# Long convolutions: the input projection and its three taps, in another layout and on other engines

### Which function is being tuned?

```python
res = u @ w_in.T + b_in                      # 128 -> 3 * 128 channels
res = res.transpose(0, 2, 1)
res = _depthwise_conv3(res, conv_w, conv_b)  # three taps a channel, zero-padded by 1 at both ends
res = res.reshape(B, ORDER + 1, D, L)        # ORDER = 2, D = 128, L = 256
x, v = res[:, :-1], res[:, -1]
h = _hyena_filter(L, D, w1, b1, w2, b2, filt_bias, filt_decay)
for n in range(ORDER):
    v = causal_convolution(v, h[n]) * x[:, n]   # written with FFTs of 2 L
return v.transpose(0, 2, 1) @ w_out.T + b_out
```

### What was edited?

The weights with taps, the bias tile and what made them are gone from loading, and so are the repeated taps from the weights that are loaded; GpSimd makes two small tiles instead, a bias per channel and a correction of the two end positions. In the projection phase ScalarE now normalises. TensorE projects once, with the weights as the stationary operand, so channels come out on partitions and a sample's three groups of 128 channels are 3 x 256 columns. ScalarE applies the centre tap with the bias, VectorE adds the two outer taps in place by six operations with shifted columns, and corrects the ends. TensorE turns the result back by six transposes, and ScalarE copies it to g. The loops are written out for all 32 samples.

```diff
             pool.tensor_copy(core.identb[:, :], core.col("ident"))
             pool.tensor_copy(core.ones_row[:, :], core.col("ones")[:, 0:1].broadcast_to([P, F_HID]))
             pool.tensor_copy(core.windows_of[:, :], core.col("windows_of"))
+            taps, b_in, total = core.col("h_taps").rearrange("p (i t) -> p i t", t=3), core.col("h_b_in"), core.h_bias
+            for n, t in enumerate((0, 2)):
+                last = pool.tensor_tensor(core.h_ends[:, :, 1 - n], taps[:, :, t], b_in, ALU.mult)
+            last.then_inc(rows_at, 1)
+            pool.wait_ge(rows_at, 1)
+            pool.tensor_scalar(core.h_ends[:, :, :], core.h_ends[:, :, :], -1.0, None, ALU.mult)
+            pool.tensor_tensor(total[:, :], taps[:, :, 0], taps[:, :, 1], ALU.add).then_inc(rows_at, 1)
+            for n, (other, op) in enumerate(((taps[:, :, 2], ALU.add), (b_in, ALU.mult), (core.col("h_conv_b"), ALU.add))):
+                pool.wait_ge(rows_at, 2 + n)
+                pool.tensor_tensor(total[:, :], total[:, :], other, op).then_inc(rows_at, 1)
             pool.wait_ge(raw_in[2], 16)
-            taps = core.col("taps").rearrange("p (t n) -> p t n", t=3)
             pool.tensor_copy(core.causal[:, :], core.col("causal"))
-            for t in range(3):
-                last = pool.tensor_tensor(core.taps_w[:, t, :], core.col("w_inT"), taps[:, t, :], ALU.mult)
-            last.then_inc(rows_at, 1)
-            b_in, cb = core.col("h_b_in")[0:1, :], core.col("conv_b")[0:1, :]
-            pool.wait_ge(rows_at, 1)
-            for t in range(3):
-                last = pool.tensor_tensor(row[:, t, :], b_in, taps[0:1, t, :], ALU.mult)
-            last.then_inc(rows_at, 1)
-            pool.wait_ge(rows_at, 2)
-            pool.tensor_tensor(row[:, 3, :], row[:, 1, :], cb, ALU.add).then_inc(rows_at, 1)
...
@@ -330,11 +325,6 @@
                                   float(G_DIM) ** -0.5, None, ALU.mult)
                 dve.tensor_copy(core.wo_lat[:, :, :].rearrange("p g n -> p (g n)"), bank(5)[:, 2 * P:2 * P + 2 * C])
 
-            def hyena_bias():
-                dve.wait_ge(bias_ps, 1)
-                for half in range(2):
-                    dve.tensor_copy(core.proj_bias[:, half, :], bank(6 + half)[:, 0:3 * C])
-
             q_chain.body(0)
...
@@ -412,18 +401,6 @@
                     last = pe.matmul(bank(5)[32 * r:32 * r + 32, at:at + C], core.col("wv_upT"),
                                      core.col("wo")[:, i * C:(i + 1) * C], start=True, stop=True)
             last.then_inc(folded, 1)
-
-            pe.wait_ge(rows_ok, 1)
-            pe.wait_ge(rows_at, 3)
-            one, e_first, e_last = (core.col(n)[0:1, 0:P] for n in ("ones", "first", "last"))
-            for half in range(2):
-                out = bank(6 + half)[:, 0:3 * C]
-                pe.matmul(out, one, row[:, 3, :], start=True, stop=False)
-                pe.matmul(out, one, row[:, 0, :], start=False, stop=False)
-                pe.matmul(out, one, row[:, 2, :], start=False, stop=False)
-                edge, r = (e_last, 4) if half == 0 else (e_first, 5)
-                last = pe.matmul(out, edge, row[:, r, :], start=False, stop=True)
-            last.then_inc(bias_ps, 1)
 
...
-        xn = sb("xn", [P, 2, 2, C])
...
         with ExitStack() as ctx2:
+            sb1 = lambda n, shape: ctx2.enter_context(nc.sbuf_tensor("hyena_" + n, shape, F32))
+            xn, xnT, mixed = sb1("xn", [P, 2, 2, C]), sb1("xnT", [P, 2, L]), sb1("mixed", [P, 2, 3, L])
+            taps = core.col("h_taps").rearrange("p (i t) -> p i t", t=3)
+            chain = Chain(sem("taps_chain"), 0)
             block = ctx2.enter_context(nc.Block())
+
+            def projected(s):
+                banks = ps[:, 2 + 2 * (s % 2):4 + 2 * (s % 2), :]
+                return [banks[:, i // 2, (i % 2) * L:(i % 2 + 1) * L] for i in range(3)]
...
 
             @block.gpsimd
             def _(pool):
-
-                pool.memset(xnT[:, :, 0:1], 0.0)
-                pool.memset(xnT[:, :, L + 1:L + 2], 0.0).then_inc(zeroed, 1)
                 for s in range(B):
-                    pool.wait_ge(normed[s % 2], done(s // 2 + 1))
+                    pool.wait_ge(normed, s + 1)
                     x = core.x[:, s].rearrange("p h c -> p (h c)")
                     pool.tensor_tensor(x, x, core.col("h_b_out"), ALU.add)
 
             @block.vector
             def _(dve):
-                prime(dve, normed, p_sb)
-
-                def norm(k, u):
-                    wait_done(dve, xT_ps[u], k)
-                    core.normalise(dve, xn[:, u], k * 2 + u).then_inc(normed[u], 1)
-
-                def step(k, first, left):
-                    for u in range(2):
-                        if left:
-                            norm(k + 1, u)
-                        dve.wait_ge(p_ps[u], done(k + 1))
-                        dve.tensor_tensor(g[:, :, k * 2 + u, :], ps[:, 2 + 2 * u:4 + 2 * u, 0:3 * C],
-                                          core.proj_bias[:, :, :], ALU.add).then_inc(p_sb[u], 1)
-
-                norm(0, 0)
-                norm(0, 1)
-                pipelined(dve, B // 2, step)
+                for s in range(B):
+                    reach(dve, centred, s + 1)
+                    out, marks = mixed[:, s % 2], []
+                    for i, p in enumerate(projected(s)):
+                        marks.append(chain.mark(dve.scalar_tensor_tensor(
+                            out=out[:, i, 0:L - 1], in0=p[:, 1:L], scalar=taps[:, i, 0:1], in1=out[:, i, 0:L - 1],
+                            op0=ALU.mult, op1=ALU.add)))
+                    for i, p in enumerate(projected(s)):
+                        chain.wait(dve, marks[i])
+                        last = chain.mark(dve.scalar_tensor_tensor(
+                            out=out[:, i, 1:L], in0=p[:, 0:L - 1], scalar=taps[:, i, 2:3], in1=out[:, i, 1:L],
+                            op0=ALU.mult, op1=ALU.add))
+                    chain.wait(dve, last)
+                    ends = out[:, :, 0:L:L - 1]
+                    dve.tensor_tensor(ends, ends, core.h_ends[:, :, :], ALU.add).then_inc(tapped, 1)
 
             @block.scalar
             def _(act):
-                act.wait_ge(zeroed, 1)
-                prime(act, xT_sb)
-                with act.Fori(0, B // 2) as k:
-                    for u in range(2):
-                        act.wait_ge(xT_ps[u], done(k + 1))
...
-                        act.activation(xnT[:, u, 1:L + 1], backwards(ps[:, u, 0:L]), ACT.Copy).then_inc(xT_sb[u], 1)
+
+                def norm(s):
+                    reach(act, xT_ps, s - 1)
+                    core.normalise_on(act, xn[:, s % 2], s).then_inc(normed, 1)
+
+                def copy_x(s):
+                    reach(act, xT_ps, s + 1)
+                    reach(act, p_ps, s - 1)
+                    act.activation(xnT[:, s % 2, :], backwards(ps[:, s % 2, 0:L]), ACT.Copy).then_inc(xT_sb, 1)
+
+                def centre(s):
+                    reach(act, p_ps, s + 1)
+                    reach(act, y_ps, s - 1)
+                    for i, p in enumerate(projected(s)):
+                        last = act.activation(mixed[:, s % 2, i, :], p, ACT.Identity, scale=taps[:, i, 1:2],
+                                              bias=core.h_bias[:, i:i + 1])
+                    last.then_inc(centred, 1)
+
+                def keep(s):
+                    reach(act, y_ps, s + 1)
+                    act.activation(g[:, :, s, :], ps[:, 6:8, 0:3 * C], ACT.Copy).then_inc(g_sb, 1)
+
+                for s in range(3):
+                    norm(s)
+                    if s == 0:
+                        copy_x(0)
+                for s in range(B):
+                    if s + 1 < B:
+                        copy_x(s + 1)
+                    centre(s)
+                    if s + 3 < B:
+                        norm(s + 3)
+                    if s:
+                        keep(s - 1)
+                keep(B - 1)
...
             @block.tensor
             def _(pe):
-                prime(pe, xT_ps, p_ps)
-
-                def turn_x(k, u):
-                    pe.wait_ge(normed[u], done(k + 1))
-                    wait_done(pe, xT_sb[u], k)
+                ident = core.col("ident")
+
+                def turn_x(s):
+                    reach(pe, normed, s + 1)
+                    reach(pe, xT_sb, s - 1)
                     for half in range(2):
-                        last = pe.transpose(ps[:, u, half * P:(half + 1) * P], xn[:, u, half, :], core.col("ident"))
-                    last.then_inc(xT_ps[u], 1)
-
-                def step(k, first, left):
-                    for u in range(2):
-                        pe.wait_ge(xT_sb[u], done(k + 1))
-                        wait_done(pe, p_sb[u], k)
-                        for half in range(2):
-                            for t in range(3):
-                                a = (1 - half) * P + 2 - t
```

(95 more changed lines are left out.)

### Where does the old version spend its time?

The page is one execution under the profiler, slowest core; times in us unless marked ns, Lnnn a source line. Parts: engine busy times, 40 slices in busy tenths (PEclk is TensorE's granted clock), DMA queues, the critical chain, the costliest instruction groups (busy, mean ns, idle before and its releaser), DMA issues. The chain is left out here.

```text
span 2059.1 us, 43641 instructions
## 1 busy us (share of the span) xinstructions
PE 1709.0 (83%) x17137; PEld 1153.3 (56%) x17137; DVE 1432.1 (70%) x2996; ACT 1075.5 (52%) x1863; POOL 162.8 (8%) x247
## 2 busy tenths in 40 slices
PE   4899996777776888757777699987978999999698
PEld 2444443455554656635555455446745777777576
DVE  7455554799994888769999433557744778788666
ACT  1788887566654233046665200225853555555387
POOL 2000000000002333300000011440000000000000
PEclk9999999899997999979999899998977999999899
DMA  5000000000000000000011200780000000000011
GB/s 208 2 2 2 2 2 1 0 1 1 1 1 1 1 1 1 1 11 31 31 42 31 92 0 0 273 311 1 0 0 2 3 3 2 3 3 3 2 36 46
DMA packets 60228, 59.35 MB, mean 29 GB/s; under 512 B 1937, under 2 KB 59537, under 8 KB 59665
## 3 DMA queue, kind: packets, MB, share of 16 engines
q1 hardware_dynamic: 60048, 56.82, 8.1%
HBM read 48.03 MB, written 8.78 MB: 28 GB/s over the span
## 5 line engine op out<-in xcount | busy, mean ns | idle before, releaser
L634 ACT ACTIVATE spike_w<-banks 128x1024 f32<-128x1024 f32 x256 | 244.7, 1025 | 44.7 <-PE banks L669 43.6
L1846 ACT ACTIVATE gqa_pr<-banks 128x768 f32<-128x768 f32 x128 | 104.3, 815 | 82.3 <-PE banks L1975 82.2
L1005 PE MATMUL banks<-wguT,fp_xqT 128*128 128x352 f32 x256 | 124.1, 573 | 25.9 <-ACT fp_xqT L944 22.0
L683 PE MATMUL banks<-spike_w,spike_vp 128*32 128x256 f32 x2048 | 137.9, 387 | 3.1 <-ACT spike_w L634 1.4
L1766 DVE TENSOR_REDUCE gqa_nmx<-banks 128x2 f32<-128x256 f32 x128 | 54.1, 423 | 112.7 <-PE banks L1964 109.9
L1405 PE MATMUL banks<-taps_w,hyena_xnT 128*128 128x384 f32 x384 | 131.4, 493 | 0.0
L1596 DVE SCALAR_TENSOR_TENSOR ternary_hl<-banks,ternary_hr 128x512 fp32r<-128x512 f32 x128 | 86.1, 691 | 62.4 <-ACT ternary_hr L1635 62.0
L151 DVE BATCH_NORM_STATS2 st<-x 128x6 f32<-128x128 f32 (+1 forms) x512 | 109.9, 283 | 18.5 <-DMA x<-scratch 10.9
L1780 DVE RECIPROCAL gqa_total<-gqa_total 128x128 f32<-128x128 f32 x128 | 120.0, 942 | 1.7 <-ACT gqa_total L1852 1.7
L1006 PE MATMUL banks<-wguT,fp_xqT 128*128 128x352 f32 x256 | 111.1, 520 | 0.0
L1016 PE MATMUL banks<-weights,fp_hq 128*128 128x128 f32 (+1 forms) x384 | 56.9, 287 | 62.0 <-DVE fp_hq L861 46.3
(11 more groups left out here) (263 smaller groups left out, 4304.9 us busy)
## 6 DMA issues: line engine op xcount, KB each, us to landing
hyena_toep<-filters SPq DMA_DIRECT2D x64, 512.0 KB, 7.9
x<-in_x SPq DMA_DIRECT2D x4, 1024.0 KB, 14.6
scratch<-x SPq DMA_DIRECT2D x16, 256.0 KB, 2.1
x<-scratch SPq DMA_DIRECT2D x16, 256.0 KB, 2.7
out<-x SPq DMA_DIRECT2D x16, 256.0 KB, 2.3
raw_weights<-in_wr SPq DMA_DIRECT2D x1, 2400.0 KB, 17.4
weights<-in_wf SPq DMA_DIRECT2D x1, 1351.5 KB, 7.9
raw_weights<-in_wr SPq DMA_DIRECT2D x1, 1187.5 KB, 12.8
```

What stands on the lines that cost most here:

```text
L634: act.activation(w[:, u % RING, 2 * half:2 * half + 2, :, :].rearrange("p g m n -> p (g m n)"), banks_of(u, half).rearrange("p a n -> p (a ...
L683: last = pe.matmul(outs[32 * g:32 * g + 32, :], vp[:, s % 2, mh, UNITS * g + j, :], w[:, u % RING, g, mh, :], start=(j == 0 and mh == 0), ...
L1005: pe.matmul(gate[:, half, :], xT_half, core.wguT[:, 0:FFN], start=True, stop=True)
L1846: act.activation(pr[:, n % 2, u], Y2, ACT.Exp).then_inc(expd, 1)
```

### How long did it take before?

| what | value |
|---|---|
| time, median of 3 runs | 2058.83 us (2058.77 to 2060.27) |
| profiled execution: its time | 2060.93 us |
| profiled execution: its span | 2059.1 us |
| TensorE matmul busy | 1709.0 us, 83% |
| VectorE busy | 1432.1 us, 70% |
| ScalarE busy | 1075.5 us, 52% |
| GpSimd busy | 162.8 us, 8% |
| mean granted TensorE clock | 0.939 of full speed |
| projection matmuls with taps (L1405) | 384 records, 131.4 us busy, 1163.1 to 1295.7 us |

### Did it help?

Change in run time: -0.69%.

| | before | after |
|---|---|---|
| time, median of 4 runs each | 2059.55 us (2058.77 to 2062.58) | 2045.65 us (2044.61 to 2047.66) |
| ratio, 95% interval | | 0.9931 (0.9914 to 0.9948) |
| span of the profiled execution | 2059.1 us | 2044.5 us |
| matmul busy on TensorE | 1709.0 us | 1649.3 us |
| VectorE busy | 1432.1 us | 1461.3 us |

The account below looks back on a forecast made before the run. The prediction took ScalarE instead of TensorE to limit the projection stage, at 3.65 us a sample. Projection gives 13 us and loading 7 us, together 20 us, so 2038 us, with a range of 2026 to 2050.

Parts of the forecast that it names:

- the sum: Whole kernel: loading gives 7 us and the projection stage 13 us, together 20 us; no other phase was counted.
- The wait for the bias matmuls and the bias copy: Loading: VectorE's 2.89 us wait for the bias matmuls and its 1.02 us of copies both go.
- The relief of VectorE: Loading: GpSimd's long products go, beside which a small VectorE operation took 0.96 us; this may give 3 us more.
- A period of 3.65 us a sample: Projection stage: time per sample after the change, 0.44 us less for each of 32 samples, 14 us before fill and drain.
- ScalarE as the limit: Projection stage: ScalarE's normalisations, copies and centre taps take 3.9 us a sample end to end, 3.4 if neighbours overlap by 0.08.
- The ring over two samples: Projection stage: VectorE 2.8, turn back 0.7, projection 1.4, centre taps 1.75 and handoffs 0.3 give 3.5 us a sample.
- the fill and drain: Projection stage: longer fill and drain take 1 us off the 14 us gain, leaving 13 us.
- The feared way: Projection stage: GpSimd's add and dependent in-place operations stretch VectorE to 4.8 us a sample; stage loses 23 us, 2075 us; slower 0.03.

### Why was the prediction right in its direction and off in its size?

**What was forecast and what came.** 2038 us with a range of 2026 to 2050 was forecast, and 2045.65 us measured: inside the range, with 13.9 us gained where some 20 were expected. The main cause of the measured outcome has three parts. The projection phase got 16.1 us shorter, because TensorE no longer makes every product three times. Loading got 8.9 us shorter, because the weights with taps and the bias tile are no longer made there. The convolution phase behind them got 8.7 us longer, because the Toeplitz tile moved in memory and the transfers that fill it fell from 383 to 348 GB/s. That the time lies inside the range is in part luck: both gains were put too low, by 5 us together, and that hid more than half of a loss that the sum did not hold.

**The step that failed: the sum ended at the projection phase.** The forecast added up loading and projection and took the rest of the kernel as unchanged. The next phase waits for its DMA transfers, and the change took tiles away ahead of the tile that they write and put two buffers behind it: its start went from 256 to 352 bytes past a multiple of 512. With 416 bytes of unused gap ahead of the tile, the changed kernel took 2036.81 us and its convolution phase 89.7 us instead of 97.1, at 384 GB/s. The kernel before with 96 such bytes took 2071.28 us beside 2061.55 us, and its phase 96.2 us instead of 88.4, at 350 GB/s. The Trainium skill's page DMA: Bandwidth & Descriptors, section How a descriptor splits into AXI transactions, says that a descriptor is cut at 256-byte boundaries of the address, and that the bytes fetched ahead of an unaligned start still cost beats of 32 bytes. An estimate by that rule, applied to the tile that is written: a row of 1024 bytes takes 32 beats from an aligned start, and 3 more from one 96 bytes past a boundary, 9%. The measured rates, 383 over 348 GB/s, differ by 10%, so the size agrees. That this is the mechanism is not shown: the page tells it of bytes that are fetched, and the rows that are read start at every multiple of 4 bytes in both kernels.

**Loading, 7 us forecast, 8.9 measured.** The wait for the bias matmuls and the bias copy, which both go, were read right, 3.9 us. The relief of VectorE from running beside GpSimd's long products was put at 3 us and came to 5 us, as the forecast saw one stretched operation and there were more: the smallest went from 0.96 to 0.28 us, two pairs with 512 columns from 1.97 to 0.89 and from 2.23 to 0.76 us. With the old loading work put back beside the new projection, and the Toeplitz tile 256 bytes past a multiple of 512 in both, the kernel took 2046.64 us, 9.8 us more than without that work, and the 0.28 us operation took 0.97 us again. The Trainium skill's GPSIMD Engine Reference, section Specifications, says that GpSimd shares its interfaces to this memory (SBUF, where the tiles are) with VectorE, and that they contend where a VectorE instruction is in a two-port mode or has two inputs there. The trace agrees in so far as these operations slowed while GpSimd's products ran. But one VectorE operation with two inputs in that memory kept its 0.73 us, and there the GpSimd product beside it took 1.70 us, where the two before it took 1.10 and 1.17.

**The projection phase, 13 us forecast, 16.1 measured.** A period of 3.65 us a sample was forecast, with ScalarE as the limit at 3.4 to 3.9 us; 3.48 us was measured. The limit was the wrong one. ScalarE was busy 63.3 of 69.2 us, 3.17 us a sample, but leaving out one of its two normalisations left the period at 3.48 us. The durations that the forecast took for ScalarE were right, 3.9 us a sample end to end, but its instructions overlapped by some 0.11 us each where 0.08 was taken, so it stood below the ring. The ring over two samples, which the forecast had as second at 3.5 us a sample, sets the period: end of the outer taps, turn back, projection, turn and copy of the next sample, centre taps, outer taps, 6.91 us for two samples. With one outer tap fewer the period was 3.24 us, with two taps and a normalisation fewer 3.04 us, somewhat over half of the work left out each time. That the forecast's ring came so near was luck: it left out the turn and the copy, 0.70 us from the start of the turn to the start of the centre taps. This was made up by the 0.3 us put down for hand-offs, by the centre taps at 1.75 us where they took 1.47, and by the projection and VectorE at 0.1 us too much each. The 31 periods give 18.9 us; the fill and drain around them took 2.8 us more than before (12.4 beside 9.6 us), where 1 us was forecast.

**The feared way did not come.** GpSimd's addition beside VectorE's in-place operations was to stretch VectorE to 4.8 us a sample. The 192 outer-tap operations took 468 to 485 ns each, although an addition of 0.64 us ran beside them in every sample. Unlike the operations slowed in loading, they read one of their inputs from the matmul banks and the other from the tile memory; no run varied that alone, so it is a difference that stands beside the result and is not shown to be its cause.

**What stays open.** The changed kernel's first 6 us of convolution have a granted TensorE clock near 0.5 (0.51 over 5 us there, 0.50 with the tile's address put back), the level of 1.2 GHz; TensorE had been busy 1.4 of the 5 us ahead of it, while the last samples drained. With the new projection and the tile 256 bytes past a multiple of 512 again the phase took 89.7 us, and 91.2 us with the old loading work besides, against 88.4 before; that the clock is the reason was not tested. Nor was it tested which step of the tile's address matters: only starts of 256 and 352 bytes past a multiple of 512 were run. The 1.1 us between loading and the convolution layer and the 0.6 us behind it are within what executions differ by: the first of these stretches took between 1107.4 and 1111.5 us in the profiles of kernels that share it.

### What carries over to other kernels?

A change that adds or removes a tile moves all tiles behind it: where a phase waits for transfers, look up the start address of the tile that they write before and after, and keep its place within 512 bytes, at the price of a small gap; here that was worth 7 to 8 us of a phase of 97. A busy share of 92% does not make an engine the limit: follow one sample through the timeline until it comes back to the same buffer, and where each step starts at the end of the last, that ring is the limit, and a cut counts by how often it stands in the ring, divided by the samples in flight. Work on GpSimd that looks hidden can slow VectorE beside it, so its removal can be worth more than its waits, here 5 us beside 3.9.

### What did the runs show of the hardware that was not expected?

Transfers with rows of 1024 bytes ran at 383 to 384 GB/s into a tile that starts 256 bytes past a multiple of 512, and at 348 to 350 GB/s into one that starts 352 bytes past it, in two kernels and in both directions, with the same source. VectorE's tensor-scalar operations with their input in the tile memory took up to 3.4 times as long (0.28 and 0.96 us) while GpSimd multiplied tiles in the same memory, and its scalar-tensor-tensor operations with one input in the matmul banks were not slowed to be seen (468 to 485 ns).
